# Two graph layers on one core: where the diagonal block of each score row is turned

### What is the reference?

```python
def _L1_gnn_ref(x, adj, weight, bias, node_w, edge_w):
    node_att = softmax(x @ node_w, axis=0)
    h = x @ edge_w
    e = h @ h.T                             # 2048 x 2048, symmetric
    e = where(adj > 0, e, -9e15)
    edge_att = softmax(e, axis=1)
    support = x @ weight
    return adj * (node_att * edge_att) @ support + bias
# before it: x = x + layer0(relu(layernorm(x)), adj); the result: x + layer1(relu(layernorm(x)), adj)
```

### What was edited?

In rows 1 to 15 the diagonal block is now written to `kept` with the transposed mask, like the blocks right of it, and read from there as the last of i+1 kept blocks; it is no longer exponentiated in `em` and transposed. `kept_span` begins one block earlier, `kept` is two blocks longer, and from row 8 on the buffers of `mask_t` alternate the other way round. From row 8 on the lo part of a row's last kept chunk is computed by VectorE and no longer by GpSimd. `bias_bc` lies in the second half of `o_sb`, and some small tensors lie elsewhere.

```diff
-        bias_bc = sb("bias_bc", [P, D])
+        o_sb = sb("o_sb", [P, 2, D])
+        bias_bc = o_sb[:, 1, :]
...
-        kept = sb("kept", [P, NT - HALF, NT - 1, P])
+        kept = sb("kept", [P, NT - HALF, NT + 1, P])
...
+        def kept_blocks(i):
+            return i + 1 if i > 0 else 0
+
+        def own_from(i):
+            return kept_blocks(i)
+
         def kept_span(i, h):
-            return max(i + 1, h * HALF), (h + 1) * HALF
+            return max(i, 1, h * HALF), (h + 1) * HALF
 
         def kept_count(i, h):
 
@@ -273,33 +280,42 @@
 
             if i >= HALF:
                 return kept[:, i - HALF, j0:j1, :]
-            at = NT - 1 - i
+            at = NT - i
             return kept[:, HALF - 1 - i, at + j0:at + j1, :]
 
         def strip_slot(i, h):
-            return h if i < HALF else i % 2
+            return h if i < HALF else (i + 1) % 2
 
         def strip_turn(i, h):
 
-            strips = [(n, g) for n in range(NT - 1) for g in range(2) if kept_span(n, g)[0] < kept_span(n, g)[1]]
+            strips = [(n, g) for n in range(NT) for g in range(2) if kept_span(n, g)[0] < kept_span(n, g)[1]]
             return [u for u in strips if strip_slot(*u) == strip_slot(i, h)].index((i, h))
...
         def kept_chunk(i, q):
-            return 4 * q, min(4 * q + 4, i)
+            return 4 * q, min(4 * q + 4, kept_blocks(i))
+
+        def chunks_of(i):
+            return (kept_blocks(i) + 3) // 4 if i < NT else 0
+
+        def pool_chunks(i):
+            return chunks_of(i) - (i >= HALF)
+
+        def pool_count(i, q):
+            return sum(pool_chunks(n) for n in range(i)) + q + 1
 
         def chunk_count(i, q):
-            return sum((n + 3) // 4 for n in range(i)) + q + 1
+            return sum(chunks_of(n) for n in range(i)) + q + 1
 
         def own_quarters(i):
-            return range(i // 4, 4)
+            return range(own_from(i) // 4, 4)
 
         def own_quarter_count(i, q):
-            return sum(len(own_quarters(n)) for n in range(i)) + q - i // 4 + 1
+            return sum(len(own_quarters(n)) for n in range(i)) + q - own_from(i) // 4 + 1
...
-                for q in range((i + 3) // 4):
+                for q in range(pool_chunks(i)):
...
             def exp_own(i):
 
-                act.wait_ge(nmax_ready, i + 1)
-                for k0, k1 in ((0, HALF), (HALF, NT)) if i == 0 else ((i, NT),):
-                    w = em[:, i % 2, k0 * P:k1 * P]
-                    nc.scalar.activation(w, w, ACT.Exp, bias=neg_max[:, i % 2:i % 2 + 1]).then_inc(p_ready, 1)
+                if own_from(i) < NT:
+                    act.wait_ge(nmax_ready, i + 1)
+                    for k0, k1 in ((0, HALF), (HALF, NT)) if i == 0 else ((own_from(i), NT),):
+                        w = em[:, i % 2, k0 * P:k1 * P]
+                        nc.scalar.activation(w, w, ACT.Exp, bias=neg_max[:, i % 2:i % 2 + 1]).then_inc(p_ready, 1)
...
-                    k0, k1 = kept_span(j, 1)
-                    k0, k1 = k0 - HALF, k1 - HALF
+                    k0, k1 = max(j + 1 - HALF, 0), HALF
...
+            def last_chunk_lo(i):
+
+                q = chunks_of(i) - 1
+                j0, j1 = kept_chunk(i, q)
+                dve.wait_ge(khi_ready, chunk_count(i, q))
+                nc.vector.tensor_tensor(pt_lo[:, j0:j1, :], kept_column(i, j0, j1),
+                                        pt_hi[:, j0:j1, :].bitcast(f32), ALU.subtract).then_inc(last_lo_ready, 1)
+
             def kept_minus_max(i, q):
 
                 j0, j1 = kept_chunk(i, q)
                 w = kept_column(i, j0, j1)
                 dve.wait_ge(mbc_done, i)
+                dve.wait_ge(kept_ready, kept_count(i, 1))
...
-                dve.wait_ge(xbias_ready, 2 + i // GT)
+                dve.wait_ge(xbias_ready, 2 if i == 0 else 1 + NG)
...
+                if i >= HALF:
+                    last_chunk_lo(i)
...
-                for j in range(max(4 * q, i), 4 * q + 4):
+                for j in range(max(4 * q, own_from(i)), 4 * q + 4):
...
-                if 4 * q < i:
-                    pe.wait_ge(klo_ready, chunk_count(i, q))
-                if 4 * q + 4 > i:
+                if q < pool_chunks(i):
+                    pe.wait_ge(klo_ready, pool_count(i, q))
+                elif 4 * q < kept_blocks(i):
+                    pe.wait_ge(last_lo_ready, i - HALF + 1)
+                if 4 * q + 4 > own_from(i):
...
-                    pe.wait_ge(p_ready, i + 2)
+                    if quarters:
+                        pe.wait_ge(p_ready, i + 2)
```

More of the change, by code:

```diff
@@ L72, in build_two_graph_blocks @@
             gate_bias = sb("gate_bias", [P, 2], f32, l0)
[L73 to L78, removed]
             s_right = sb("s_right", [P, NT], f32, l0)
@@ L90, in build_two_graph_blocks @@
             coef_a = sb("coef_a", [P, GT], f32, l0)
+            ab_hi = sb("ab_hi", [P, NT, 2, DE], f32r, l0)
+            ab_lo = sb("ab_lo", [P, NT, 2, DE], f32r, l0)
+            adj_ring = sb("adj_ring", [P, NT, GN], f32r, l0)
+            e_hi = sb("e_hi", [P, ER, 2, GN], f32r, l0)
+            e_lo = sb("e_lo", [P, ER, 2, GN], f32r, l0)
+            sl_bc = sb("sl_bc", [P, N], f32, l0)
             yb, ya = z_sb[:, 0, :, :], z_sb[:, 2, :, :]
@@ L130, in build_two_graph_blocks @@
         row_coef = sb("row_coef", [P, 2])
-        o_sb = sb("o_sb", [P, 2, D])
         v_sb = sb("v_sb", [P, NT])
@@ L195, in build_two_graph_blocks @@
         kexp_ready, khi_ready, klo_ready = sem("kexp_ready"), sem("khi_ready"), sem("klo_ready")
+        last_lo_ready = sem("last_lo_ready")
         cmr_ready = sem("cmr_ready")
@@ L330, in _ @@
             sp.dma_start(bgc_bc[:, :], b_gcnb.partition_broadcast(P)).then_inc(vec_loaded, 16)
-            sp.dma_start(bias_bc[:, :], bias.partition_broadcast(P)).then_inc(vec_loaded, 16)
+            sp.dma_start(bias_bc, bias.partition_broadcast(P)).then_inc(vec_loaded, 16)
             sp.dma_start(gate_bias[:, 0:1], ba.partition_broadcast(P)).then_inc(vec_loaded, 16)
@@ L424, in _ @@
             pool.wait_ge(vec_loaded, 64)
-            nc.gpsimd.tensor_scalar(bias_bc[:, :], bias_bc[:, :], 0.5, None, ALU.add).then_inc(xbias_ready, 1)
+            nc.gpsimd.tensor_scalar(bias_bc, bias_bc, 0.5, None, ALU.add).then_inc(xbias_ready, 1)
             pool.wait_ge(xbias_ready, 1)
@@ L440, in _ @@
                 xs = x_sb[:, g * GT:(g + 1) * GT, :]
-                nc.gpsimd.tensor_tensor(xs, xs, bias_bc[:, :].unsqueeze(1).broadcast_to([P, GT, D]), ALU.add
+                nc.gpsimd.tensor_tensor(xs, xs, bias_bc.unsqueeze(1).broadcast_to([P, GT, D]), ALU.add
                                         ).then_inc(xbias_ready, 1)
             for i in range(1, NT):
-                for q in range((i + 3) // 4):
+                for q in range(pool_chunks(i)):
                     j0, j1 = kept_chunk(i, q)
@@ L657, in exp_own @@
             def exp_own(i):
-                act.wait_ge(nmax_ready, i + 1)
-                for k0, k1 in ((0, HALF), (HALF, NT)) if i == 0 else ((i, NT),):
-                    w = em[:, i % 2, k0 * P:k1 * P]
-                    nc.scalar.activation(w, w, ACT.Exp, bias=neg_max[:, i % 2:i % 2 + 1]).then_inc(p_ready, 1)
+                if own_from(i) < NT:
[3 more added lines that the diff above has]
+                        nc.scalar.activation(w, w, ACT.Exp, bias=neg_max[:, i % 2:i % 2 + 1]).then_inc(p_ready, 1)
             def transposed_hi(i, q):
-                j0 = max(4 * q, i)
+                j0 = max(4 * q, own_from(i))
                 m = own_quarter_count(i, q) - 1
@@ L695, in _ @@
                 quarters = list(own_quarters(i))
-                chunks = (n + 3) // 4 if n < NT else 0
+                chunks = chunks_of(n)
                 if i > 0:
-                    kept_hi(i, (i + 3) // 4 - 1)
+                    kept_hi(i, chunks_of(i) - 1)
                 if 1 < n < HALF:
@@ L1416, in column_maximum @@
                 if before > 0:
-                    pe.wait_ge(sub_ready, chunk_count(before, (before + 3) // 4 - 1))
+                    pe.wait_ge(sub_ready, chunk_count(before, chunks_of(before) - 1))
                 nc.tensor.transpose(ps[:, row_bank(i), 0:P], found, ident[:, :]).then_inc(colt_done, 1)
```

### What did one profiled run look like?

One profiled execution on the slowest core, in us unless ns is written; L12 is line 12 of the kernel. 1 busy time (PEld: TensorE's weight loads), 2 busy tenths in 40 slices (PEclk: granted clock), 3 DMA queues, 4 the chain that ended last, 5 costly groups with the idle time before them and its releaser, 6 DMA issues.

```text
span 382.2 us, 7593 instructions
## 1 busy us (share of the span) xinstructions
PE 375.0 (98%) x2896; PEld 360.6 (94%) x2896; DVE 314.7 (82%) x639; ACT 265.2 (69%) x417; POOL 81.3 (21%) x90
## 2 busy tenths in 40 slices
PE   7999999999999999999999999999999999999996
PEld 4999999999999999999998989999999999999996
DVE  5896699997999699969889779879899976776762
ACT  4876888886878687867366667656576766766671
POOL 1432001000000005000102800011202322345553
PEclk9999999999999999999999999999999999999999
DMA  7863033553433333000052046543444432211001
GB/s 241 243 206 111 2 110 112 174 156 110 111 111 110 110 110 111 0 2 0 2 178 85 0 113 207 172 135 116 131 129 146 152 99 70 86 54 55 15 16 42
DMA packets 21526, 39.47 MB, mean 103 GB/s; under 512 B 2028, under 2 KB 8952, under 8 KB 21496
## 3 DMA queue, kind: packets, MB, share of 16 engines
q1 hardware_dynamic: 12760, 22.03, 18.6%
q0 software_dynamic: 8448, 16.78, 14.8%
q10 hardware_dynamic: 288, 0.27, 0.2%
HBM read 36.97 MB, written 2.10 MB: 102 GB/s over the span
## 4 chain that ended last, share of the span: by engine, by line
PE 93%; DVE 2%; issue 2%; DMA 1%; ACT 1%; DVEq 0%
PE ps L315 22%; PE ps L1319 8%; PE ps L1334 8%; PE ps L1320 8%; PE ps L1336 8%; PE ps L1335 8%; PE ps L1449 8%; PE ps L1451 8%; PE ps L1450 8%; PE ps L1433 3%; DMA mask_t<-in_adj_t_dram 1%; PE ps L1220 1%; PE ps L1191 1%; PE ps L1202 1%; PE ps L1278 0%
## 5 line engine op out<-in xcount | busy, mean ns | idle before, releaser
L1449 PE MATMUL ps<-s_hi,pt_hi 128*128 128x258 f32 x256 | 75.1, 294 | 0.1
L1334 PE MATMUL ps<-ab_hi,e_hi 128*128 128x258 f32 x256 | 72.4, 283 | 0.0
L1451 PE MATMUL ps<-s_hi,pt_lo 128*128 128x258 f32 x256 | 72.2, 282 | 0.0
L1335 PE MATMUL ps<-ab_lo,e_hi 128*128 128x256 f32 x256 | 72.1, 282 | 0.0
L1336 PE MATMUL ps<-ab_hi,e_lo 128*128 128x258 f32 x256 | 72.1, 281 | 0.0
L1450 PE MATMUL ps<-s_lo,pt_hi 128*128 128x256 f32 x256 | 71.9, 281 | 0.0
L447 POOL TENSOR_TENSOR pt_lo<-kept,pt_hi 128x512 fp32r<-128x512 f32 (+3 forms) x36 | 43.6, 1235 | 114.0 <-ACT pt_hi L684 114.0
L1319 PE MATMUL ps<-ab_hi,adj_ring 128*128 128x258 f32 x256 | 62.0, 282 | 0.0
L1320 PE MATMUL ps<-ab_lo,adj_ring 128*128 128x258 f32 x256 | 61.8, 282 | 0.0
L1336 PEld LDWEIGHTS ps<-ab_hi,e_lo 128*128 128x128 f32 x256 | 48.6, 190 | 0.0
L1319 PEld LDWEIGHTS ps<-ab_hi,adj_ring 128*128 128x128 f32 x256 | 48.4, 189 | 0.2 <-DVE ab_lo L794 0.2
(11 more groups left out here) (153 smaller groups left out, 826.5 us busy)
## 6 DMA issues: line engine op xcount, KB each, us to landing
adj_ring<-in_adj_t_dram POOLq DMA_DIRECT2D x16, 1024.0 KB, 5.5
mask<-in_adj_dram SPq DMA_DIRECT2D x10, 512.0 KB, 4.1
mask_t<-in_adj_t_dram SPq DMA_DIRECT2D x8, 512.0 KB, 3.8
out_dram<-o_sb SPq DMA_DIRECT2D x16, 128.0 KB, 1.7
x_sb<-in_x_dram SPq DMA_DIRECT2D x3, 512.0 KB, 6.2
mask_t<-in_adj_t_dram SPq DMA_DIRECT2D x2, 448.0 KB, 6.2
mask<-in_adj_dram SPq DMA_DIRECT2D x2, 448.0 KB, 6.3
mask_t<-in_adj_t_dram SPq DMA_DIRECT2D x2, 384.0 KB, 3.7
```

Of the source, the lines that this page charges most:

```text
L1334: nc.tensor.matmul(ps[:, t, 0:DX], hi, ab_hi[:, j, 0, 0:DX], start=(j == 0), stop=False)
L1335: nc.tensor.matmul(ps[:, t, 0:D], hi, ab_lo[:, j, 0, 0:D], start=False, stop=False)
L1449: nc.tensor.matmul(o[:, 0:DX], pt_hi[:, j, :], s_hi[:, j, :], start=(j == 0), stop=False)
L1451: last = nc.tensor.matmul(o[:, 0:DX], pt_lo[:, j, :], s_hi[:, j, :], start=False, stop=(j == NT - 1))
```

### How long did it take before?

| what | us |
|---|---|
| time, median of 3 (383.51 to 383.94) | 383.53 |
| profiled execution: its own time | 383.93 |
| profiled execution: span | 382.2 |
| TensorE matmul busy | 375.0 (98%) |
| VectorE busy | 314.7 (82%) |
| ScalarE busy | 265.2 (69%) |
| GpSimd busy | 81.3 (21%) |
| chain that ended last | 93% TensorE |

### What did the forecast say?

TensorE, which never pauses from row 1 of the second layer, was taken as the bound: 383.5 - 1.65 (transposes) + 0.7 (rows 4 to 6) + 3.5 (pause) + 0.3 (clock) = 386.3 us, range 382.3 to 388.8.

### What happened to the run time?

New time over old: 1.0223, so slower.

| | before | after |
|---|---|---|
| time, median us | 383.52 (383.22 to 383.94) | 391.99 (391.84 to 393.08) |
| profiled span, us | 382.2 | 390.2 |
| VectorE busy, us | 314.7 | 332.5 |
| TensorE matmul busy, us | 375.0 | 376.9 |
| share of TensorE in the chain that ended last | 93% | 69% |

The ratio after to before is 1.0223, 95% interval 1.0211 to 1.0235: 8.5 us slower, where 2.8 us slower was forecast and 388.8 us was the upper end of the range.

A forecast was written before the change was run, and what follows sets the result against it.

The forecast's parts named there:

- The pause of 3.5 us: Before row 7's transposes TensorE waits 3.5 us for row 8's late mask load, the mask and the exponential, winning none back.
- The clock, put at 0.3 us: After TensorE's pause at row 7 the granted clock may fall partly to its lower level, estimated at 0.3 us on average.
- The lo parts from row 8 on run beside TensorE and cost nothing: From row 8 on, the lo parts moved to VectorE were to run beside TensorE and add no time.
- 0.7 us lost in rows 4 to 6 to the wider strips: One more 128x128 addition per row on VectorE, without room in rows 4 to 6, holds TensorE back about 0.7 us.
- The gain of 1.65 us by 15 transposes: TensorE drops one transpose in each of rows 1 to 15, at 0.11 us each: 1.65 us gained.

### Why was the prediction right in direction and too small by 5.7 us?

The main cause of the 8.5 us is one load with one buffer too few. The diagonal block gave row 7 a strip in the first half, which took the buffer that row 8's transposed mask had used; that mask could be loaded only once row 7's second strip was kept, and ScalarE made it ahead of row 7's exponentials, for which TensorE waited. Making that one mask later, with the same load and the same work, took the time from 391.99 to 386.76 us: 5.2 of the 8.5. This cause was forecast, but at 3.8 us with its clock; the rest of the loss is what the forecast lacked. It came from work that was moved to VectorE and from VectorE's own small operations, which wait for GpSimd.

Point by point:

- **The pause of 3.5 us: right.** The changed kernel's trace has 3.46 us, link by link as it was summed up: load 3.8 us, mask 1.0, exponential 1.1. Two small errors offset each other: the strip was kept until 305.40 us and not 305.06, and TensorE came to the transposes at about 307.8 us and not 307.54.
- **The clock, put at 0.3 us: the term was mis-sized.** It measured about 1.6 us. The granted clock was 0.52 from 313.0 to 316.3 us, and the score matmuls of that stretch took 3.31 us against 1.83 with the mask made later; the pair before it lost another 0.11. In the one of the kernel's four executions with a granted clock of 0.991, in place of 0.996, the time was 1.1 us longer still. The 0.3 us was an average for a loss that might come or not, and was taken from the end of the kernel before, where a stretch that begins 1.9 us after the last matmul has 0.70. The Trainium skill, "TensorE: Matmul & The Clock Gate", section "HAM oscillation", says that waits between bursts of matmuls let the gate fall back to half rate, so that the next burst starts slow. This trace agrees on the halving, but the first 1.4 us or so of the burst ran at full rate.
- **"The lo parts from row 8 on run beside TensorE and cost nothing": this step failed, and it was the largest term of what the forecast lacked.** With them back on GpSimd and row 8's mask made later, the kernel took 384.02 us and not 386.76: 2.74 us. With them back alone it was 2.6 to 2.7 us at the same granted clock (2.05 between the medians). About half of that hangs on `row_coef`, the product of the next point: with that product made cheap the lo parts cost 1.37 us (384.22 against 382.85), and put alone into the kernel before, where it is cheap in most of the last rows, 1.25 us. The eight chunks took VectorE 7.7 us, a mean of 0.96 us each and up to 1.76, where the first four, with GpSimd at rest, took 0.28 to 0.68 us. VectorE had idle time there only on average: in rows 13 to 15 it finishes row i-2 late, and TensorE may not begin the products of row i before that (0.35, 0.38 and 1.10 us of waiting).
- **Not in the sum at all: row_coef.** This product of two 128x1 columns went from a mean of 0.36 to 0.83 us. In seven of the late rows its start had slipped from 0.01 to 0.08 us ahead of GpSimd's lo operation to 0.06 to 0.12 us behind, and there it waited that operation out; what moved the start was not traced, but it came with the diagonal block's part, as the mean was still 0.86 us with the lo parts back on GpSimd. Computed by tensor_scalar it took 0.21 us behind GpSimd as well, and that alone took 2.54 us off the kernel that had the mask made later, and 1.17 us off the one that also had its lo parts on GpSimd. The Trainium skill, "SBUF — State Buffer", section "SBUF: two separate sides", calls the ports that VectorE and GpSimd share "an **exclusive lock**, not a bandwidth split", which an instruction of VectorE with two SBUF inputs needs. The trace agrees: 1.24 us for 128x1 where it began behind GpSimd, 0.16 where it began ahead.
- **0.7 us lost in rows 4 to 6 to the wider strips: the size was about right, the reason is in doubt.** Where TensorE spreads a row's maximum, the changed kernel was 0.63 us ahead of the kernel before in row 5 and 0.24 behind in row 7: 0.87 us lost. With `row_coef` by tensor_scalar it was 0.44 to 0.46 us ahead in row 7, and with the tensor_tensor 0.24 to 0.40 behind. The additions were there in both, so VectorE's time decides, and the wait of `row_coef` took a good part of it. But the tensor_scalar gives back more than the change had taken: the first six `row_coef` took 2.96 us before, 4.33 after, and 1.3 by tensor_scalar. So what the added 128x128 additions (0.28 us each) cost on their own was not told apart.
- **The gain of 1.65 us by 15 transposes: its mechanism showed, its full size did not.** With the pause and the lo parts out of the way, TensorE gained 0.48 us on the kernel before from row 9 to row 15, 0.08 us a row, near the 0.11 us of the estimate. With the row_coef wait gone too the kernel took 382.85 us against 383.69, a gain of 0.84 us, part of which may belong to the cheaper row_coef, as the kernel before had the dear one (0.51 to 1.05 us) in five rows too. That part wasn't told apart.

The steps from 391.99 down are 5.23 (mask), 2.74 (lo parts) and 1.17 us (row_coef); in the other order the last two are 2.54 (row_coef) and 1.37 (lo parts), as each makes the other worse. Less the gain of 0.84 they come to 8.3 of the 8.5 us; most of the remainder is that the kernel before measured 383.52 us beside the changed kernel and 383.69 beside the last one. The tensors that the change moved elsewhere in memory lie so in the kernel of 382.85 us too, so the loss isn't theirs.

### What carries over to other kernels?

When a change gives an iteration a piece of work that it hadn't before, count anew who holds each rotating buffer at the turn from one regime to the next, and follow an engine's loop in order from the load that now comes later: one mask that is made ahead of an unrelated exponential stopped TensorE for 3.46 us, and the clock took about 1.6 us more. Price an operation that is moved to VectorE by where its operands lie and what GpSimd does at that moment, not by its element count. A tiny tensor_tensor on two SBUF columns took 1.24 us here, as long as an addition of 128x1024 (1.22); as a tensor_scalar it took 0.21 us.

### What did the runs show of the hardware that was not expected?

- A tensor_tensor of VectorE with both inputs in SBUF waited for the whole of the GpSimd tensor_tensor that had begun 0.06 us before it: 1.24 us for 128x1, against 0.16 us where it began 0.07 us ahead. With one input in PSUM VectorE was not slowed: 128x512 with one input in PSUM had a mean of 0.68 us before and after. A tensor_scalar with a tensor and a column as its scalar, both in SBUF, took 0.21 us beside GpSimd.
- The low clock came late. TensorE paused for 3.46 us, ran about 1.4 us at 2.4 GHz (granted clock 0.94 over 311 to 313 us), then 3.3 us at 1.2 GHz (0.52) while it was busy without a gap, and then was back at full rate. It cost about 1.6 us in that execution, and one of the kernel's four, with a mean granted clock of 0.991 and not 0.996, took 1.1 us longer.
